# Order of the loads of masks, x, g and the rows of q in the first pair of a four-layer kernel

**Profile.** One profiled execution on the slowest core, in us unless ns is written; L12 is line 12 of the kernel. 1 busy time (PEld: TensorE's weight loads), 2 busy tenths in 40 slices (PEclk: granted clock), 3 DMA queues, 4 the chain that ended last, 5 costly groups with the idle time before them and its releaser, 6 DMA issues.

```text
span 646.3 us, 13071 instructions
## 1 busy us (share of the span) xinstructions
PE 634.3 (98%) x4222; PEld 439.9 (68%) x4222; DVE 443.3 (69%) x699; ACT 468.5 (72%) x740; POOL 13.9 (2%) x25
## 2 busy tenths in 40 slices
PE   8999999998999999999999999999999999999997
PEld 8999999863747474747474747474747484847473
DVE  5622212288686868686868686868686968696974
ACT  5421112479897979797979797979796979796973
POOL 4200000100000000000000000000000000000000
PEclk9999999999999999999999999999999999999999
DMA  8411050999697979797979697979797979797960
GB/s 330 153 36 63 32 160 37 328 374 384 222 339 265 332 270 335 267 338 264 341 263 343 258 326 276 335 267 330 272 325 277 315 287 324 278 314 288 324 228 33
DMA packets 89520, 170.26 MB, mean 263 GB/s; under 512 B 9762, under 2 KB 14754, under 8 KB 89506
## 3 DMA queue, kind: packets, MB, share of 16 engines
q1 hardware_dynamic: 89218, 169.69, 74.7%
q10 hardware_dynamic: 288, 0.40, 0.3%
HBM read 161.67 MB, written 8.39 MB: 263 GB/s over the span
## 4 chain that ended last, share of the span: by engine, by line
PE 74%; DMA 10%; SPq 8%; issue 4%; ACT 2%; DVE 1%; ACTq 0%; DVEq 0%; POOL 0%; POOLq 0%
PE d L894 27%; PE c L856 16%; DMA out_x<-out_sb 10%; PE r L776 8%; PE c L776 5%; PE r L833 5%; SPq L258 4%; PE r L820 3%; PE d L776 3%; PE turn_ps L878 2%; PE c L870 2%; ACT w_right L433 2%; SPq L243 1%; PE c L868 1%; SPq L242 1%
## 5 line engine op out<-in xcount | busy, mean ns | idle before, releaser
L433 ACT ACTIVATE w_right<-mask_right,minus_c,twice_c 128x512 f32<-128x512 int32 x256 | 188.1, 804 | 0.0
L433 ACT ACTIVATE w_left<-mask_left,minus_c,twice_c 128x512 f32<-128x512 int32 x256 | 185.6, 803 | 0.0
L856 PE MATMUL c<-pv_hi,yt 128*128 128x448 f32 (+1 forms) x512 | 164.1, 386 | 0.0
L623 DVE TENSOR_TENSOR w_left<-w_left,q_raw 128x1024 f32<-128x1024 f32 x128 | 154.6, 1220 | 3.1 <-ACT w_left L433 1.5
L623 DVE TENSOR_TENSOR w_right<-w_right,q_raw 128x1024 f32<-128x1024 f32 x128 | 148.8, 1217 | 4.8 <-ACT w_right L433 4.8
L894 PE MATMUL d<-w_right,x3t 128*64 128x512 f32 (+1 forms) x512 | 112.7, 587 | 3.1 <-DVE w_right L623 3.1
L894 PE MATMUL d<-w_left,x3t 128*64 128x512 f32 (+1 forms) x512 | 115.2, 592 | 0.0
L856 PEld LDWEIGHTS c<-pv_hi,yt 128*128 128x128 f32 x512 | 96.3, 188 | 17.2
L856 PE MATMUL c<-pv_lo,yt 128*128 128x512 f32 (+1 forms) x256 | 97.3, 380 | 0.0
L894 PEld LDWEIGHTS d<-w_right,x3t 128*64 128x64 f32 x512 | 36.0, 137 | 77.1 <-issue 57.5
L894 PEld LDWEIGHTS d<-w_left,x3t 128*64 128x64 f32 x512 | 33.9, 136 | 57.5 <-issue 50.7
(11 more groups left out here) (112 smaller groups left out, 680.1 us busy)
## 6 DMA issues: line engine op xcount, KB each, us to landing
mask_left<-in_mask SPq DMA_DIRECT2D x128, 512.0 KB, 6.8
mask_right<-in_mask SPq DMA_DIRECT2D x128, 512.0 KB, 8.8
x_in<-in_x SPq DMA_DIRECT2D x16, 512.0 KB, 6.2
out_x<-out_sb SPq DMA_DIRECT2D x31, 256.0 KB, 2.5
a_raw<-in_labelers SPq DMA_DIRECT2D x32, 128.0 KB, 4.3
q_raw<-in_w3t SPq DMA_DIRECT2D x8, 512.0 KB, 5.8
m_raw<-in_m2ext SPq DMA_DIRECT2D x7, 580.0 KB, 9.3
m_raw<-in_w SPq DMA_DIRECT2D x6, 512.0 KB, 3.4
```

The costliest lines, as they stand in the source:

```text
L433: ins = nc.scalar.activation(slot(s, False)[:, b, :], slot(s)[:, b, :], ACT.Identity, scale=twice_c[:, bass.ds(2 * q + b, 1)], bias=minus_ ...
L623: nc.vector.tensor_tensor(slot(s, False), slot(s, False), wide, ALU.add).then_inc(w_ok, 1)
L856: ins = mm(c_ps[h][:, 0:n_cols], yt[:, k, a, :], b[:, k, cols], start=(k == 0 and n == 0), stop=False)
```

**Timings so far.**

- median of 3 runs: 647.6 us (645.97 to 648.68)
- profiled execution, its own time: 648.19 us
- its span in the profile: 646.3 us
- TensorE busy: 634.3 us (98%)
- ScalarE busy: 468.5 us (72%)
- VectorE busy: 443.3 us (69%)
- one `to_sign` activation (two for a step): 804 ns
- one merge of a step on VectorE: 1220 ns
- all transfers over the span: 170.26 MB, 263 GB/s
- transfers in 112 to 120 us: 277 GB/s, DMA share 0.82
- transfers in 120 to 130 us: 333 GB/s, DMA share 0.96
- transfers in 130 to 140 us: 371 GB/s, DMA share 1.03
- TensorE busy in 120 to 130, 130 to 140, 140 to 150, 150 to 160 us: 10.00, 9.95, 9.32, 8.45 us
- granted TensorE clock in all of these: 1.00

**Task.**

```python
# x: (32, 64, 1024)
x = x + (x @ W0.T + 0.5 * (x @ lora_A[labeler]) @ lora_B.T)       # layer 0, rank 32, A picked per item
x = x + einsum('bct,bcd->bdt', x, weights1[condition])            # layer 1, 64x64 matrix picked per item
logits = x @ Wr.T + 5 * one_hot(language)                         # layer 2: 8 experts of rank 16, top 2
gates  = top-2 softmax of logits, spread over the 8 experts
x = x + (x @ W2.T + 2 * sum_e gates[e] * (x @ A[e].T) @ B[e].T)
sign = 2 * mask - 1                                               # layer 3: mask is (32, 1024, 1024) int32
x = x + (x @ W3.T + b + (x @ sign) * coeff[:, None, None])
```

**Modification.** After rows 0 to 3 of q, SyncE waits for the eighth low-rank step, loads the masks of steps 4 to 7 and then the next pair's x and g. Rows 4 to 7 of q follow, then the next pair's a, then the masks of steps 8 to 15. Before, the order was rows 0 to 5 of q, x and g, rows 6 and 7 of q, a, and the masks of steps 4 to 15. No other engine's program changes.

```diff
             for k in range(KT):
                 sp.wait_ge(m2_used, k + 1)
                 sp.dma_start(q_raw[:, k, :], w3_v[k]).then_inc(q_in[k], 16)
-                if k == 5:
+                if k == 3:
+                    sp.wait_ge(m2_used, KT)
                     sp.wait_ge(y_done, 2)
+                    for s in range(4, KT):
+                        load_mask(0, s)
                     load_x(1)
                     load_g(1)
             sp.wait_ge(a_lo_ok, 1)
             load_a(labelers_of(1))
-            for s in range(4, STEPS):
+            for s in range(KT, STEPS):
                 load_mask(0, s)
```

**Predicted.** The prediction took TensorE, 98% busy, to bound the kernel. It added 4.0 us of TensorE standstill to 647.6 us for a forecast of 651.6 us, range 648.2 to 653.6.

**Effect.** New time over old: 1.0114, so slower.

The changed kernel takes 655.5 us, the median of 4 runs (655.3 to 656.8), against 647.9 us before: 1.0114 times as long, 95% interval 1.0077 to 1.0151. It is slower, and by about twice what was forecast.

The account below looks back on a forecast made before the run.

Parts of the forecast that it names:

- the direction: Whole kernel: slower by over 0.5% at chance 0.65, within 0.5% at 0.32, faster by over 0.5% at 0.03.
- That nothing waits for the masks of steps 4 to 7: First pair: these masks come sooner, but ScalarE takes step 4 only behind a_hi(1), at once; no gain was counted.
- The chain from a late a over ScalarE's copy of x3b to a standstill of TensorE: Before the x3b turn: a_hi 4.7 us late, x3_copy 4.1 us late, TensorE still about 4 us; ScalarE's later work equally late.
- The landing of a: Next pair's a: issued at about 130.2 us, behind 4.75 MB taking 13.5 us at 350 GB/s, landing near 136.5 to 137.
- The way to 648.2 us: Rival: a overtakes the rows of q and lands by 133 us, wait under 1 us; within 0.5% had chance 0.32.
- What pair 1 gives back: In pair 1, behind the first pair: may give back 0.5 us at most.
- The forecast of 4.0 us: TensorE's standstill before the x3b turn, about 4 us, added in full to the kernel's time.

**Why the prediction fell short: the direction right, two terms of the sum wrong.**

**The main cause.** The change puts four masks of 512 KB ahead of the next pair's a (the low-rank matrices picked for it, 256 KB) in SyncE's queue, and issues x, g and four rows of q only behind these masks, so that all nine large transfers stand ahead of a in a queue that had run empty. It is issued at 129.3 and not at 125.0 us and is converted at 138.6 and not at 132.0 us. ScalarE's fixed order makes the first copy of x3b (the input of layer 3) wait behind that conversion, and TensorE waits for the copy: 6.06 us of standstill. In the work behind it TensorE's clock is granted at 0.50, which costs another 2.5 us. With a alone moved ahead of the masks, and all else as changed, the time from the first pair's exponent to the second's was 36.42 us, against 45.27 with the change and 36.70 before; the kernel took 650.0 us against 648.3 for the kernel before in the same session, a ratio of 1.0022 whose interval (0.9993 to 1.0050) holds no difference, nor does it exclude 0.5%. With nothing but the four masks moved ahead of a the kernel took 653.8 us, and the time between the two exponents was 42.68 us: 5.98 of the 8.57 us.

**That nothing waits for the masks of steps 4 to 7, and that their coming sooner brings nothing: right.** ScalarE takes the mask of step 4 only behind the conversion of a, and had not waited for a mask there. With these masks early and a early too, the first pair was 0.28 us shorter, and the kernel not faster.

**The chain from a late a over ScalarE's copy of x3b to a standstill of TensorE: right.** Each link showed: 7.16 us of waiting for a, the copy late, 6.06 us of standstill ahead of the turn. Right too is that the lateness passes through the rest of the pair in full: with the clock kept at 1.00 by extra matmuls it took 30.48 us from that copy to the next pair's exponent, and 30.82 before the change.

**The landing of a: mis-sized.** The prediction had it land at 136.5 to 137 us, ScalarE late by 4.7 us and TensorE still for 4 us. ScalarE was late by 6.6 us (138.64 - 132.02), and TensorE stood still for 6.06. The issue was not at fault, as a left 0.9 us sooner than reckoned. The sum took the bytes ahead of a (4.75 MB), divided them by a rate of 350 GB/s, and added a little. Windows of 2 us of the changed kernel show what moved:

```profile
120.00:122.00 2.00, 2.00 (x17) 1.98 (x16) 0.93 (x2) 1.46 (x4) 0.61 (x2) 1.00 0.13 26
122.00:124.00 2.00, 2.00 (x16) 1.86 (x15) 1.09 (x4) 2.00 (x4) 0.00 (x0) 1.00 0.85 214
124.00:126.00 2.00, 2.00 (x11) 1.60 (x10) 0.10 (x2) 0.89 (x2) 0.00 (x0) 1.00 0.82 296
126.00:128.00 2.00, 2.00 (x11) 1.64 (x10) 0.41 (x2) 0.00 (x0) 0.00 (x0) 1.00 1.05 405
128.00:130.00 2.00, 2.00 (x11) 1.71 (x10) 1.56 (x11) 0.29 (x1) 0.00 (x0) 1.00 1.08 387
130.00:132.00 2.00, 2.00 (x12) 1.81 (x11) 1.79 (x4) 0.28 (x1) 0.00 (x0) 1.00 1.01 391
132.00:134.00 2.00, 2.00 (x11) 1.73 (x11) 0.29 (x1) 0.00 (x0) 0.09 (x1) 1.00 1.03 412
134.00:136.00 2.00, 1.15 (x6) 0.72 (x4) 0.00 (x0) 0.00 (x0) 0.83 (x2) 1.00 1.03 387
136.00:138.00 2.00, 0.00 (x0) 0.00 (x0) 0.00 (x0) 0.00 (x0) 0.63 (x2) 1.00 1.04 376
```

The last column times 2 us, summed, is 5.8 MB by 138 us, and with 0.6 us more at the same rate 6.0 MB by 138.6. Nine transfers of 0.524 MB, g and a itself are 5.0 MB. So about 1.0 MB that moved before a was usable was issued behind a, as the masks of steps 8 and on; at 390 GB/s that is 2.6 us. The average rate was no lower than assumed. What was wrong was to let a land when the bytes ahead of it are through. The surplus is not peculiar to this place: with a issued directly behind x and g, 3.9 MB had moved when it was converted at 133.12 us, and 2.9 MB stood ahead of it and in it.

A delay between the last packet and the use explains only a part. Behind rows 0 to 3 of q the queue of the changed kernel ran empty: its packets moved at 197, 148, 66, 16 and 16 GB/s in the windows of 0.25 us from 119.25 us on, and at 0 from 120.5 us, and GpSimd took up the last of these rows at 120.93. That is a delay of at most 0.7 us, or 0.3 MB at 390 GB/s (an estimate from these numbers). That the rest comes from DMA engines which run ahead into later transfers while others still work at a is how I read it; no run shows the engines one by one. The Trainium skill ("DMA: Bandwidth & Descriptors", section "Queues, rings and completion order") states that one copy is split over up to 16 rings and that completion is not first in, first out for an issuing engine. The surplus of 1.0 MB agrees with that, but does not prove it.

**The way to 648.2 us, that a overtakes the rows of q and lands by 133 us: it did not happen.** GpSimd took up the fourth of those rows, the last transfer ahead of a, at 137.82 us, before ScalarE took up a at 138.64:

```profile
137.82 0.45 POOL L351 TENSOR_TENSOR q_raw<-q_raw,ident 128x128 f32<-128x128 f32 x1 [0.87 <-DMA q_raw<-in_w3t]
```

What stands ahead of a counted in full: with a issued ahead of the four rows of q it was converted at 133.12 us.

**The clock: left out of the sum.** The prediction priced the standstill at its own length. The clock was granted at 0.50 from about 140.1 to 147 us, and the work from the turn to the first product took 5.10 us, not 2.77. With 22 extra matmuls in the standstill, and ScalarE waiting no less for a (7.43 us), the clock stayed at 1.00, that stretch took 2.83 us, and the kernel took 653.0 us and not 655.5: 2.5 us for the clock. The traces give nearly the same: 2.33 us more in that stretch and 0.31 us more in the 16 products behind it (3.96 against 3.65 us). The Trainium skill ("TensorE: Matmul & The Clock Gate", Part 1) states that the gate has two settings, half and full; the windows of 1 us agree, with 0.50 or 1.00 in all that hold no change between them.

**What pair 1 gives back: a little too small.** At most 0.5 us was allowed; 0.75 us came, and the same 32.02 us between the exponents of pair 1 and pair 2 (32.77 before) stood in all three traces in which a was 5 us late or more: with the change, with only the four masks moved ahead of a, and with TensorE kept busy.

The sum as it should have been: 6.06 of standstill and 2.5 of clock are 8.6 us, which is the 8.57 measured in the first pair; less 0.75 in the second, and 0.6 in small differences elsewhere, it is 7.2 us of span. The forecast of 4.0 us was short by 2.1 us of waiting and 2.5 us of clock.

**What to carry to other kernels.**

When loads are put in another order, look first for the small transfer that ends up behind the large ones, and at what stands behind its consumer in that engine's program: here 256 KB that belong to the next pair held up a copy of this pair. Reckon its landing by the bytes ahead of it plus about 1 MB of those behind it, when a queue as deep as this one runs at 390 GB/s (1.0 MB in each of the two cases summed here; no other depth was tried). A standstill of TensorE can cost more than its length: 6.06 us cost 8.6 and 4.52 us cost 6.0, while 0.81 us cost 0.7.

**What the runs showed of the hardware that I had not expected.**

- Around a standstill of 6.06 us TensorE's clock went to 0.50 some 1.1 us before the work began again, and around one of 4.52 us half a microsecond after it; it stayed there for 5.8 us and 3.4 us of work. Behind idle times of 1.22 and 0.81 us it stayed at 1.00.
- A queue that had run empty moved 214 and 296 GB/s in the first 4 us of masks from 122 us, and 376 to 412 GB/s from 126 us on.
- VectorE and GpSimd were slower beside each other. Where four additions of GpSimd into q fell beside five merges of VectorE (a issued directly behind x and g), the merges took 6.81 us and each addition 1.42 us; apart from each other, in the changed kernel, five merges took 5.76 us and an addition 0.45 us.
- Executions of the kernel before differed by 5 us (645.9 to 650.9) with the clock in full, and those with a issued ahead of everything by 8.3 us (645.5 to 653.8). The profiled execution of the latter had 8.3 us of TensorE's waiting for g behind the first pair, that of the kernel before 3.3 us; these are two kernels, and whether the difference is chance was not settled.
